# The mixture of experts dealt out over the second half of a bidirectional recurrence

## What was changed

`gru` now only stores its arguments, and `mixture` calls one function, `recur`, that holds both stages in a single block. The recurrence works in blocks of 8 steps (one PSUM bank for all gates of a block, two banks in turn) and its first 100 iterations of 16 steps run alone. From iteration `FIRST` on, a tile of the mixture (256 columns: 16 tokens from each end x 8 images) is started in every iteration, and its pieces stand behind the steps that the `AT_` constants name, up to 44 steps after the tile's start; three iterations without steps of the recurrence follow the last one. The sigmoids are written as tanh, the reciprocal root as a power on GpSimd, the softmax over the two chosen as tanh, so that ScalarE keeps one activation table. The gate's sums and differences, the ranking's sums and some small sums run on GpSimd. The expert products use halves of the array (two experts side by side). In a step, the product for the candidate state comes first and one signal follows the last of the three.

```diff
...
+    LATER.update(wih=wih, whh=whh, gvec=gvec, xparts=xparts)
+NE = 8
+NP = NE // 2
+IT = 2 * T8
+NIT = S // IT
+TILES = NIT // 2
+FIRST = TILES + 1
...
+AT_GATE, AT_GATED, AT_MIX, AT_SUM, AT_CENTER, AT_SQUARE, AT_MEAN = 3, 6, 7, 8, 8, 10, 11
+AT_VAR, AT_RSTD, AT_NORM, AT_BASE, AT_ROUTE, AT_KEEP, AT_RANK, AT_CHOOSE = 13, 13, 14, 15, 15, 17, 18, 20
+AT_SHARE, AT_COMB, AT_TURN, AT_CT, AT_SPLIT, AT_B2 = 22, 22, 23, 24, 26, 28
+AT_UP = (25, 29, 33, 37)
+SPREAD, GELU, WEIGH, DOWN = 1, 2, (2, 4), 5
+AT_OUT = 44
...
+        G = [bank("g_G0"), bank("g_G1")]
+        RZ = [g[:, 0:2 * T * B].rearrange("p (g t b) -> p g t b", g=2, t=T) for g in G]
+        NX = [g[:, 2 * T * B:].rearrange("p (t b e) -> p t b e", t=T, e=2) for g in G]
+        A_, B_, W, Y = (bank("m_" + k) for k in "ABWY")
+        U = [bank("m_U0"), bank("m_U1")]
...
+        def due(i, at, j):
+            if at % IT != j:
+                return None
+            n = i - FIRST - at // IT
+            return n if not isinstance(n, int) or 0 <= n < TILES else None
+        def iterations(eng, body):
+            def pairs(first, last):
+                with nc.Fori(0, (last - first) // 2, engines=[eng.engine], hint_back_edge=True) as k:
+                    for u in (0, 1):
+                        body(2 * k + (first + u), (first + u) % 2, first > FIRST)
+            body(0, 0, False)
+            pairs(1, FIRST - 1)
+            for i in range(FIRST - 1, FIRST + 4):
+                body(i, i % 2, True)
+            pairs(FIRST + 4, NIT - 2)
+            for i in range(NIT - 2, NIT + 3):
+                body(i, i % 2, True)
...
-            def state(part, u, j, low, last=False):
-                for g, dst in enumerate((RZ[u][:, 0, j], RZ[u][:, 1, j], NX[u][:, j, :, 0])):
-                    m = mm(dst, wh1[:, g, :], part[:])
-                    if not low:
-                        m = mm(dst, wh2[:, g, :], part[:])
-                    if last and g == 1:
-                        m.then_inc(gates_ready, 1)
...
+            def state(part, w1, w2, u, j, last=False):
+                twice = part[:].unsqueeze(2).broadcast_to([128, B, 2])
+                for g, dst, src in ((2, NX[u][:, j], twice), (0, RZ[u][:, 0, j], part[:]), (1, RZ[u][:, 1, j], part[:])):
+                    for w in (w1, w2):
+                        if w is not None:
+                            m = mm(dst, w[:, g, :], src)
                 if last:
-                    m.then_inc(nh_ready, 1)
+                    m.then_inc(gates_ready, 1)
...
+                if more and j >= 2:
+                    n = len(PROJ) // (T - 2)
+                    for q in range(n * (j - 2), n * (j - 1)):
+                        m = project(1 - u, q)
+                    if j == T - 1:
+                        m.then_inc(projected, 1)
+                if more or j < T - 1:
+                    to = (u, j + 1) if j < T - 1 else (1 - u, 0)
+                    pe.wait_ge(zh1_ready, s + 1)
+                    state(zh1, wz1, wz2, *to)
+                    pe.wait_ge(zh2_ready, s + 1)
+                    state(zh2, wz1, None, *to)
+                    pe.wait_ge(zn1_ready, s + 1)
+                    state(zn1, wh1, wh2, *to)
+                    pe.wait_ge(zn2_ready, s + 1)
+                    state(zn2, wh1, None, *to, last=True)
...
+                n = due(i, AT_CENTER, j)
+                if n is not None:
+                    pe.wait_ge(on["summed"], n + 1)
+                    if not (isinstance(n, int) and n == 0):
+                        pe.wait_ge(on["comb_kept"], n)
+                    mm(B_[:, 0:TW], center[:], h2[:]).then_inc(on["centered"], 1)
+                n = due(i, AT_MEAN, j)
+                if n is not None:
+                    pe.wait_ge(on["squared"], n + 1)
+                    mm(A_[:, 0:TW], mean[:], sq[:]).then_inc(on["var_ready"], 1)
...
+                for p in range(NP):
+                    n = due(i, AT_UP[p], j)
+                    if n is not None:
+                        if p or not (isinstance(n, int) and n == 0):
+                            pe.wait_ge(on["gelu_done"], n * NE + 2 * p)
+                        for a in (0, 1):
+                            last = mm(U[a][:, 0:TW], w_up[half[a], p].rearrange("p e c -> p (e c)"),
+                                      xn[(odd + FIRST + AT_UP[p] // IT) % 2][half[a], :])
+                        last.then_inc(on["up_done"], 1)
+                    n = due(i, AT_UP[p] + SPREAD, j)
+                    if n is not None:
+                        if p == 0:
+                            pe.wait_ge(on["comb_split"], n + 1)
+                        if p or not (isinstance(n, int) and n == 0):
+                            pe.wait_ge(on["weighted"], n * NE + 2 * p)
+                        for a in (0, 1):
+                            last = mm(W[:, TW * a:TW * a + TW], sel16[:, p, a, :], cs[:])
+                        last.then_inc(on["spread"], 1)
...
+                for p in range(NP):
+                    n = due(i, AT_UP[p] + DOWN, j)
+                    if n is not None:
+                        pe.wait_ge(on["weighted"], n * NE + 2 * p + 2)
+                        for a in (0, 1):
+                            last = mm(Y[half[a], 0:TW], w_dn[:, p, :], hm[a][:], start=False, stop=p == NP - 1)
+                        last.then_inc(on["down_done"], 1)
...
+            def body(i, odd, live):
+                for j in range(IT):
+                    if steps(i):
+                        recurrence(i, j)
+                    if j == 0 and isinstance(i, int) and i == FIRST:
+                        pe.wait_ge(ready, 3)
+                    if live:
+                        mixture(i, odd, j)
...
+                A(rz[:, :, :, 1], RZ[u][:, :, j, :], ACT.Tanh, scale=0.5 * unscale).then_inc(rz_ready, 1)
...
+                for p in range(NP):
+                    n = due(i, AT_UP[p] + GELU, j)
+                    if n is not None:
+                        act.wait_ge(on["up_done"], n * NP + p + 1)
+                        if p or not (isinstance(n, int) and n == 0):
+                            act.wait_ge(on["weighted"], n * NE + 2 * p)
+                        for a in (0, 1):
+                            A(hg[a][:], U[a][:, 0:TW], ACT.Gelu, bias=b1[:, p:p + 1]).then_inc(on["gelu_done"], 1)
...
+                n = due(i, AT_NORM, j)
+                if n is not None:
+                    dve.wait_ge(on["rstd_ready"], n + 1)
+                    V.tensor_tensor(xn[(odd + FIRST + AT_NORM // IT) % 2][:], B_[:, 0:TW], rs[:], ALU.mult).then_inc(on["normed"], 1)
...
+                for p in range(NP):
+                    for a in (0, 1):
+                        n = due(i, AT_UP[p] + WEIGH[a], j)
+                        if n is not None:
+                            dve.wait_ge(on["spread"], n * NP + p + 1)
+                            dve.wait_ge(on["gelu_done"], n * NE + 2 * p + a + 1)
+                            if p or not (isinstance(n, int) and n == 0):
+                                dve.wait_ge(on["down_done"], n * NP + p)
+                            V.tensor_tensor(hm[a][:], hg[a][:], W[:, TW * a:TW * a + TW], ALU.mult).then_inc(on["weighted"], 1)
...
+                n = due(i, AT_RSTD, j)
+                if n is not None:
+                    pool.wait_ge(on["var_kept"], n + 1)
+                    P.tensor_tensor(rs[:], var[:], root[:].broadcast_to([128, TW]), ALU.pow).then_inc(on["rstd_ready"], 1)
...
```

More of the change, by code:

```diff
@@ L631 @@
 WSCALE = 256.0
-T16 = 16
-NBLK = S // T16
+T8 = 8
+NBLK = S // T8
 def prepare(nc, consts, tok, txt, xparts, resid):
@@ L818, in gru @@
-        block = ctx.enter_context(nc.Block())
[L820 to L825, removed]
-        flat = lambda t: t.rearrange("p a b -> p (a b)")
+        center, mean = mb("center", [128, 128]), mb("mean", [128, 128])
+        gf, gr = mb("gf", [128, 128]), mb("gr", [128, 128])
+        ow, rw = mb("ow", [128, 128]), mb("rw", [128, 2 * NE])
@@ new lines, in recur @@
+        gate, dif, both, mix, h2, sq, var, rs = (mb(k, [128, 2 * IT * HB]) for k in ("gate", "dif", "both", "mix", "h2", "sq", "var", "rs"))
+        xn, base = ([mb(f"{k}{u}", [128, 2 * IT * HB]) for u in (0, 1)] for k in ("xn", "base"))
+        NG = 4
+        lg, lc, two_l, less, share, part, rank, chosen, comb = (
+            mb(k, [128, NG, NE]) for k in ("lg", "lc", "two_l", "less", "share", "part", "rank", "chosen", "comb"))
+        beat, lead = mb("beat", [128, NG, NE, NE]), mb("lead", [128, NG, NE, NE])
@@ L829, in _, with steps @@
+        def steps(i):
+            return range(IT) if not isinstance(i, int) or i < NIT else ()
         @block.sync
@@ new lines, in _, with load_tile @@
+            sp.wait_ge(link, 1)
+            for a in (0, 1):
+                r = slice(C * a, C * a + C)
+                sp.dma_start(gf[r, r], gru_w[0:C, 0:C]).then_inc(shifted, 16)
+                sp.dma_start(gr[r, r], gru_w[C:128, 0:C]).then_inc(shifted, 16)
```

(298 more changed lines are left out.)

475 lines of the change are left out of this document (121 added, 354 removed).

## What the kernel has to compute

```python
xn = layer_norm(x, ln_g, ln_b)
fwd_out = gru_scan(xn, ...)                       # 3168 steps, each needs the step before
rev_out = gru_scan(xn[:, ::-1], ...)[:, ::-1]     # the same from the other end
g = sigmoid(concatenate([fwd_out, rev_out]) @ gate_w.T + gate_b)
h = h + (g * fwd_out + (1 - g) * rev_out) @ out_w.T + out_b + residual
...
t = _layernorm(h)                                 # then the mixture: 8 experts, the best 2 weighted
probs = softmax(t @ router_w.T); rw, re = top_k(probs, 2); combine = rw / rw.sum()
for e in range(8):
    out = out + combine[:, e:e+1] * (gelu(t @ w1[e] + b1[e]) @ w2[e] + b2[e])
h = h + out
```

## Baseline

| | before |
|---|---|
| time, median of 3 | 10045.49 us |
| profiled execution: its time, its span | 10047.38 us, 10043.2 us |
| busy share of the span: TensorE, weight loads, VectorE, ScalarE, GpSimd | 88%, 53%, 64%, 53%, 17% |
| mean granted clock of TensorE | 0.724 |
| one weighting product of the mixture on VectorE, 384 columns (x528) | 554 ns |
| one GELU on ScalarE, 384 columns (x528) | 581 ns |
| one sum on GpSimd, 384 columns (x66) | 995 ns |

### Profiler output for the unedited kernel

One profiled execution on the slowest core, in us unless ns is written; L12 is line 12 of the kernel. 1 busy time (PEld: TensorE's weight loads), 2 busy tenths in 40 slices (PEclk: granted clock), 3 DMA queues, 4 the chain that ended last, 5 costly groups with the idle time before them and its releaser, 6 DMA issues. The chain is left out here.

```text
span 10043.2 us, 298486 instructions
## 1 busy us (share of the span) xinstructions
PE 8800.6 (88%) x110718; PEld 5309.7 (53%) x110718; DVE 6411.7 (64%) x30815; ACT 5372.7 (53%) x14913; POOL 1697.7 (17%) x1094
## 2 busy tenths in 40 slices
PE   7888888888886479999999999999999997888888
PEld 4545454554553156666666666666666664344333
DVE  6777776777775666666666666666666664444444
ACT  6777776777775334444444444444444443444444
POOL 4555554555552000000000000000000000000000
PEclk9999999999998655555555555555555556999999
DMA  0000000000001300000000000000000001111110
GB/s 21 13 12 12 12 12 14 20 20 20 18 19 48 104 26 11 10 10 11 10 10 11 10 10 11 10 10 11 11 10 11 11 10 31 33 31 34 32 34 24
DMA packets 308262, 196.07 MB, mean 20 GB/s; under 512 B 189905, under 2 KB 298881, under 8 KB 307601
## 3 DMA queue, kind: packets, MB, share of 16 engines
q1 hardware_dynamic: 307856, 189.74, 6.7%
HBM read 99.05 MB, written 90.57 MB: 19 GB/s over the span
## 5 line engine op out<-in xcount | busy, mean ns | idle before, releaser
L950 ACT ACTIVATE g_rz<-g_RZ 128x32 f32<-128x32 f32 x3168 | 631.9, 199 | 2614.8 <-PE g_RZ L868 2594.3
L868 PEld LDWEIGHTS g_RZ<-g_zh,g_wh 128*128 128x128 f16 x19002 | 987.7, 108 | 1462.9 <-DVE g_zh L1009 1324.0
L868 PE MATMUL g_RZ<-g_zh,g_wh 128*128 128x16 f16 x19002 | 1473.1, 180 | 288.4 <-DVE g_zh L1009 9.9
L1004 DVE TENSOR_TENSOR_SCAN g_pre_n<-g_rz,g_NX 128x32 f32<-128x32 f32 x3168 | 699.7, 221 | 1469.4 <-ACT g_rz L950 1469.4
L868 PE MATMUL g_RZ<-g_zn,g_wh 128*128 128x16 f16 x19002 | 1557.4, 180 | 4.4 <-issue 2.4
L868 PE MATMUL g_NX<-g_zn,g_wh 128*128 128x16 f16 x9501 | 1273.7, 188 | 0.0
L1150 POOL TENSOR_TENSOR m_base<-m_h,m_xn 128x384 f32<-128x384 f32 x66 | 65.7, 995 | 6786.9 <-DVE m_xn L1313 6786.1
L868 PE MATMUL g_NX<-g_zh,g_wh 128*128 128x16 f16 x9501 | 1178.8, 188 | 0.0
L868 PEld LDWEIGHTS g_RZ<-g_zn,g_wh 128*128 128x128 f16 x19002 | 997.1, 108 | 180.2 <-DVE g_zn L1017 2.2
L478 POOL TENSOR_TENSOR s<-s,mx 128x784 f32<-128x784 f32 x512 | 866.2, 1692 | 1035.4 <-DVE mx L562 1014.0
L952 ACT ACTIVATE g_omz<-g_rz,g_one_s 128x16 f32<-128x16 f32 x3168 | 974.1, 307 | 103.2
(11 more groups left out here) (223 smaller groups left out, 16744.9 us busy)
## 6 DMA issues: line engine op xcount, KB each, us to landing
hist<-g_h SPq DMA_DIRECT2D x198, 128.0 KB, 1.7
g_x<-x_hi SPq DMA_DIRECT2D x396, 32.0 KB, 1.8
g_x<-x_lo SPq DMA_DIRECT2D x396, 32.0 KB, 1.8
m_fr<-hist SPq DMA_DIRECT2D x66, 192.0 KB, 3.1
m_rev<-hist SPq DMA_DIRECT2D x66, 192.0 KB, 3.2
m_res<-resid SPq DMA_DIRECT2D x66, 192.0 KB, 3.1
out<-m_y SPq DMA_DIRECT2D x66, 192.0 KB, 1.9
tok<-xo SPq DMA_DIRECT2D x64, 196.0 KB, 2.0
```

The source lines that it names most:

```text
L868: return nc.tensor.matmul(dst, a, b, start=start, stop=True, skip_group_check=True)
L950: nc.scalar.activation(rz[:, :, :, 1], RZ[u][:, :, j, :], ACT.Sigmoid, scale=unscale).then_inc(rz_ready, 1)
L1004: V.tensor_tensor_scan(pre_n[:].rearrange("p b e -> p (b e)"), rz[:, 0].rearrange("p b e -> p (b e)"), NX[u][:, j].rearrange("p b e -> p ( ...
```

## On the chip

Run time went up by 32.3%.

The kernel takes 13288.62 us after the change (median of four runs, 13267.92 to 13305.77) against 10047.01 us before on the same chip: a ratio of 1.3227, with a 95% interval of 1.3204 to 1.325. It became 32% slower.

What follows compares the result with a forecast made beforehand. It took the serial recurrence, then the TensorE-bound mixture, as limits: 10045 us minus the 1655 us mixture, plus 79 and 618 for longer steps and 45 for last tiles, gave 9130; overlap made it 9100, between 8750 and 9500.

Steps and rivals of the forecast that it cites:

- pieces that wait for another engine in the same step (the row sum, the power on GpSimd): Second-half steps: mixture pieces waiting for another engine cost about 0.10 us, about what faster state products give back.
- the clock staying at half: TensorE's clock stays at 0.50; mixture products become about 2755 us, kernel ends near 10,670 us; slower given 0.09.
- The frame of the sum: Whole kernel: 10045 - 1655 + 1584 x 0.05 + 1584 x 0.39 + 45 = 9130 us, overlap bringing about 9100.
- The stretch of the second half's steps: Second half: 0.92 us of mixture products a step against 0.58 us of room; 1584 x 0.39 us (618) added.
- The clock was expected to rise to the mixture's level: TensorE in the second half: longer products bring the clock up from 0.50 to 0.95, shrinking projection to about 0.20 us.
- The room that the prediction gave the mixture in a step: TensorE between state products: 0.78 us, 0.40 projection and 0.38 idle; room 0.58 us once projection shrinks to 0.20.
- The third product after the last operand: Gates in every step wait for one more product, about 0.05 us; 79 us over the first half's 1584 steps.
- The 45 us for the last tiles after the last step: End of the kernel: the mixture's last tiles finish after the recurrence's last step, adding 45 us.

## Review

### Why the prediction was wrong

The prediction was 9100 us, between 8750 and 9500, with 0.90 for faster. The kernel took 13288.62 us.

- **The main cause of the measured outcome is one instruction: the reciprocal root of the layer norm as a power on GpSimd, 41.14 us for 128x256 elements, 99 times, with VectorE standing in order before the normalisation that needs it for 39.2 us each time (3882 us in all).** With a product instead of the power at the same place (so the row's scale is not the reciprocal root), and nothing else changed, the kernel took 9451.7 us, and the wait fell to 1.2 us in all; with the power on half of the columns 11314.4 us; with the root alone back on ScalarE, table loads and all, 9638.1 us. So the change with its root on ScalarE is a gain of 4%, with a product in the root's place 6%, and the power turns it into a loss of 32%.

- **The step that failed** was the term that put "pieces that wait for another engine in the same step (the row sum, the power on GpSimd)" at about 0.10 us a step, 1.6 us a tile. That term should have been 39.2 us a tile, 2.45 us a step. The prices of GpSimd at hand were of sums, differences and products (995 ns for a sum of 384 columns, 1507 ns for a product of 784), and the power was booked as if it were one of them; no row of the kernel before held a power. An operation without a row is an unknown, and with a consumer one step behind it in the recurrence's own engine it was the strongest way to slower. The prediction named another one instead, the clock staying at half.

- **Could a later consumer have hidden it?** Not all of it by these numbers, though it wasn't run. With the product in the power's place 16 steps, the time of one tile, last 16 x 2.137 = 34.2 us, and GpSimd was busy 515.6 us in 58.5 tiles, 8.8 us a tile, 8.2 without the product. With the power it needs 49.3 us a tile, so GpSimd alone would set the pace: an estimate of 99 x (49.3 - 34.2) = 1495 us more, about 10,950 us, still slower than before.

- **The frame of the sum** (take the separate mixture away, add what each step becomes longer, add the last tiles) was right. In the kernel with the product the parts add up: 10045 - 1655 (the separate mixture) + 1600 x 0.027 (steps without mixture) + 1568 x 0.617 (steps with it) + 54 (from the last scan at 9392.1 us to the end) = 9455 us, against 9451.7 measured. The parts are that run's own, so this shows that no other stage moved, and not that the terms were forecast well. That 9451.7 lies inside the stated range, 48 us below its upper bound, confirms little, as the next point shows.

- **The stretch of the second half's steps was too small**: 0.39 us a step was forecast and 0.617 us was measured with the product in place, which is 356 us over 1568 steps (the prediction counted 1584, but the last of the 99 tiles starts after the last step), about all of the distance between 9100 and 9452. The clock was expected to rise to the mixture's level (0.95). It was 0.65 on average over two windows of 1000 us, between its level of 1.2 GHz (0.50 when the recurrence ran alone) and 2.4 GHz, with TensorE's modelled busy share at 93%. Two waits that the sum held at nothing are in that run's trace: TensorE stood 96.3 us in 936 steps for the tiles' loads, up to 0.10 us a step, and VectorE's first part of the new state took 210 ns on average in place of 150, up to 0.06 us a step. The room that the prediction gave the mixture in a step, 0.40 us of projection and 0.38 us idle, was read from the weight loads' row. The row of the products at the same moment, in the trace of the kernel before, is longer:

```profile
6000.85 0.85 PE L868 MATMUL g_NX<-g_x,g_wi 128*64 128x128 f16 x3
```

0.85 us of products leave TensorE no idle time there. The ends of products are modelled, so the true room lies open; how the missing 0.23 us a step divides among the clock, the room and the two waits was not separated.

- **The third product after the last operand** was put at 0.05 us a step; a step of the first half, which holds all changes of the recurrence together, became 0.027 us longer (1.547 against 1.520). The 45 us for the last tiles after the last step came out as 54 with the product in place.

- **One activation table in place of several** is worth little beside what was given for it: with two loads a tile back on ScalarE (1283 ns each) and one more activation the kernel took 186 us more than with the product, 1.9 us a tile. The power that saved them cost 39.2 us a tile. The Trainium skill, page "ScalarE: Activation LUTs", section "Rules for kernel authors", budgets about 2.7 us for a switch of tables; in the trace with the root on ScalarE a load took 1283 ns and the next activation began 0.02 us behind it, about 1.3 us in all, and the measurement decides.

### What to carry to other kernels

Price every operation on the engine that is to run it; a sum on GpSimd says nothing of a power there. An operation that no trace at hand has timed is best timed alone before its place in a schedule is chosen, above all when an engine of a serial loop takes its result in order, since whatever it lacks then stops the loop. When a large restructuring ends far off, look for a single line with a long mean in the chain of waits before judging the restructuring: here one word of it (`pow`) was worth 3837 us, and the rest, with the root computed on ScalarE, was a gain of 4%.

### What the runs showed of the hardware

GpSimd's power of 32-bit floats took 41.14 us for 256 columns of 128 partitions and 20.72 us for 128, which is 159.5 ns a column; its 99 calls differ by less than 0.03 us although their data differ. A product of 128x256 took 625 ns at the same place with the same operands, so the power cost 66 times as much. VectorE's product of 128x256, with other operands (one of them in PSUM), took 424 ns in the kernel after. The Trainium skill, page "GPSIMD Engine Reference", section "8. Key points", says that VectorE is about twice as fast for elementwise work. For the product the trace is near it (625 against 424 ns, 1.5 times); a power on VectorE was not timed, so no run here shows that ratio. Twice VectorE's 424 ns for a product would have been no price for GpSimd's power of 41,140 ns.

The granted clock of TensorE did not follow its modelled busy share: 0.50 (its level of 1.2 GHz) at 93% in the recurrence alone (1870.03 of 2000 us before), a mean of 0.65 at 93% with the mixture dealt out and the product in the power's place, 0.95 (close to its level of 2.4 GHz) at 88% in the separate mixture.
